# Two-product slots of a fused attention kernel: the output projection between the two query products

## The chip, the cores and the metric

One core of a Trainium2 chip runs the whole program. The metric is the device time of one execution in microseconds (us). The kernel before took 607.66 us, the median of 3 runs (607.61 to 608.68). The profiled execution, from which all rows below come, took 608.34 us; its span from the first to the last instruction is 606.4 us.

## The reference, cut to what matters

Eight batch rows of 128 positions and width 512 pass through grouped-query cross attention (32 query heads, 8 key-value heads of 128) and then a feed-forward layer with LoRA experts, all in float32:

```
q = (layernorm(x) @ Wq + bq).reshape(B, L, NKV, G, HDIM)
k_, v_ = split(ctx @ Wkv + bkv)
scores = einsum('blkgd,bmkd->bkglm', q, k) * scale
attn = softmax(scores)
o = einsum('bkglm,bmkd->blkgd', attn, v)
x = x + o @ Wo + bo
x = x + ffn(layernorm(x))
```

The change lies in the attention part. Its order of work is changed and nothing that is computed.

## The kernel before, in words

**Units and slots.** The attention runs over 64 units. Unit u is key-value head g = u // 8 with batch row b = u % 8. Each engine runs a loop over slots u from -8 to 65, and each slot holds parts of several units, so that the engines work on neighbouring units side by side. "w" below is u % 8, the place of a slot in its group of eight.

**TensorE (PE) in slot u.** The loop at L1296 issues, in this order: `scores(u+3)` (L1171, eight float32 matmul passes of 128 columns), the slot's query products `product(g, i)` (L1153, six matmuls of 512 columns each), the attention `attend(u+1)` (L1188, three matmuls) and the output projection `project(u)` (L1198, twelve matmuls, three for each of four heads). Each value is split into a high and a low part, so that one exact product is three matmuls: high with high, high with low, low with high.

**Which slots have two products.** The query projection of the next head is done by 14 products per head (pairs a and b, each with products 1 to 7). `NEXT_SLOTS` puts two of them into slots w = 0 to 5 and one into w = 6 and 7; for the last head (`LAST_SLOTS`) there are two in slots 48 to 52 and one in 53 to 56. So 41 slots have two products (0 to 5, 8 to 13, and so on to 40 to 45, and 48 to 52) and 16 have one. `projects_first(u)` (L283) chooses between two orders: with one product, projection ahead of attention; with two, attention ahead of projection, which then ends the slot.

**What the two products of a slot are.** Products 1, 6, 7 and 4 go through `qx_ps` and are taken over by ScalarE (`store_qx`, L697); products 2, 5 and 3 go through `qy_ps` and are taken over by VectorE (`store_qy`, L966). By `NEXT_ORDER` the second product of a slot is a2 in w = 0, b2 in w = 1, b6 in w = 2, b7 in w = 3, b4 in w = 4, b5 in w = 5. VectorE takes the second product of w = 0, 1 and 5; ScalarE that of w = 2, 3 and 4.

**VectorE (DVE) in slot u** works strictly down the list at L1052: `pt_low(u+1)` (low part of the probabilities), `maxes(u+3)`, the slot's `store_qy`, `normalise(u+3)` (a reciprocal and a multiply), `turn_blocks(u+3)` (transpose), `ot_low(u+1)` (low part of the attended values, L953), then `add_y(u)` (adds the projection to y, L959). In slots that project first, `add_y(u)` stands ahead of `ot_low(u+1)`.

**ScalarE (ACT) in slot u** (L794): `store_pt(u+1)`, in w = 0 the high parts of Wo for heads 2 and 3, `exps(u+3)`, the slot's `store_qx`, `store_ot(u+1)` (L730, high part of the attended values), the high parts of query weights for seven products later, and in w = 7 the high parts of Wo for heads 0 and 1.

**GpSimd (POOL) in slot u** (L597): in w = 0 the low parts of Wo for heads 2 and 3, then the low parts of the query weights, and in w = 7 the low parts of Wo for heads 0 and 1. `low_o` (L560) writes `wo_lo`.

**Waits that the change touches.** `project(u)` waits for `ot_low(u)`, for `add_y(u-1)`, and, in w = 0, ahead of each head for its `wo_lo`. `attend(u+1)` waits for `pt_low(u+1)` and `ot_low(u)`. `scores` of the first unit of a head waits for the `store_qx` of product b4 (L1176), which stands in the slot before it.

**The DMA queue (SP)** moves the probabilities of each unit out and back in another order (`swap_blocks`, L367) after `turn_blocks`, and loads weights. Its order is written out and has no part in the change.

Of the kernel before, what the change touches and what calls it, by code (L numbers as in the profile page):

```python
# [78 lines left out]
def x_count(g, pair, prod):  # L79
    return X_GROUP * g + [k for k in ORDER[g] if k[1] in SUM_X].index((pair, prod)) + 1  # L80


def y_count(g, pair, prod):
    return Y_GROUP * g + [k for k in ORDER[g] if k[1] not in SUM_X].index((pair, prod)) + 1


def slot_products(u):

    return IN_SLOT.get(u, [])


def build(nc, x, ctx_t, wq, wk, wv, wo, bq, bk, bv, bo, w_base, b_base, lora_a, lora_b,
          router_w, router_b, prior, active, out):
    stack = ExitStack()
    with stack:
# [175 lines left out]
        def job_freed(bank, before=len(JOBS)):  # L271

            kind, m = JOBS[max(n for n in range(before) if JOB_BANK[n] == bank)]
            return (vlo_stored if kind == "v" else k_stored), m + 1

        def ffn_batches(u):
            turn, mix = u - (UNITS - B + 1), u - (UNITS - B + 2)
            return (turn if 0 <= turn < B else None), (mix if 0 <= mix < B else None)

        def unit(u):  # L280
            return 0 <= u < UNITS

        def projects_first(u):  # L283

            return u <= LAST and len(slot_products(u)) < 2

        def by_head(raw):

# [6 lines left out]
        LAST = UNITS - B  # L295
# [812 lines left out]
        def _(pe):  # L1108
            def three(dst, terms, start=True, stop=True, onto=False):

                n = len(terms)
                for i, (s_hi, s_lo, m_hi, m_lo) in enumerate(terms):
                    nc.tensor.matmul(dst, s_hi, m_hi, start=start and i == 0, stop=False, skip_group_check=onto)  # L1113
                    nc.tensor.matmul(dst, s_hi, m_lo, start=False, stop=False, skip_group_check=onto)  # L1114
                    ins = nc.tensor.matmul(dst, s_lo, m_hi, start=False, stop=stop and i == n - 1, skip_group_check=onto)  # L1115
                return ins
# [36 lines left out]
            def product(g, i):  # L1153

                pair, prod = ORDER[g][i]
                k, n = PAIR[pair], NQ * g + i
                pe.wait_ge(wq_lo_done, n + 1)
                if prod == 1 and g:
                    pe.wait_ge(qx_stored, x_count(g - 1, pair, 4))
                if prod in (6, 7, 4):  # L1160
                    pe.wait_ge(qx_stored, x_count(g, pair, {6: 1, 7: 6, 4: 7}[prod]))
                if prod == 2 and g:
                    pe.wait_ge(qy_stored, y_count(g - 1, pair, 3))
                if prod in (5, 3):
                    pe.wait_ge(qy_stored, y_count(g, pair, {5: 2, 3: 5}[prod]))
                bank = qx_ps[:, k, :] if prod in SUM_X else qy_ps[:, k, :]
                s, blk = n % RING, X_BLOCK[prod]
                three(bank, [(wq_hi[:, s, c, :], wq_lo[:, s, c, :], xn_hi[:, blk, c, :], xn_lo[:, blk, c, :])
                             for c in range(2)], start=prod in (1, 2, 5), onto=prod in (6, 7, 4, 3)).then_inc(q_done, 1)

            def scores(v):  # L1171

                g, b = divmod(v, B)
                if b == 0:
                    pe.wait_ge(k_in[g % 2], 16 * (g // 2 + 1))
                    pe.wait_ge(qx_stored, x_count(g, "b", 4))  # L1176
                    pe.wait_ge(qy_stored, y_count(g, "b", 2))
                if b == 4:
                    pe.wait_ge(qy_stored, y_count(g, "b", 3))
                pe.wait_ge(exped, v - 1) if v >= 2 else pe.wait_ge(*job_freed(v))  # L1180
                cols = slice((b % 4) * P, (b % 4 + 1) * P)
                for h in range(H):
                    q = q_one[:, h, cols] if b < 4 else q_two[g % 2][:, h, cols]
                    ins = nc.tensor.matmul(score_ps[:, v % 2, h * P:(h + 1) * P], q, k_t[g % 2][:, b * P:(b + 1) * P],  # L1184
                                           start=True, stop=True)
                ins.then_inc(scored, 1)

            def attend(t):  # L1188

                g, b = divmod(t, B)  # L1190
                if b == 0:
                    pe.wait_ge(v_in[g % 2], 32 * (g // 2 + 1))
                pe.wait_ge(ptlo_stored, t + 1)
                pe.wait_ge(otlo_stored, t) if t else pe.wait_ge(*job_freed(2))
                three(att_ps[:, :], [(v_hi[g % 2][:, b, :], v_lo[g % 2][:, b, :], pt_hi[:, :], pt_lo[:, :])]
                      ).then_inc(attended, 1)

            def project(u):  # L1198

                g, b = divmod(u, B)  # L1200
                par = u % 2
                pe.wait_ge(otlo_stored, u + 1)
                pe.wait_ge(y_added, u) if u else pe.wait_ge(*job_freed(3))
                for h in range(H):
                    if b == 0:
                        pe.wait_ge(wo_lo_done, H * g + h + 1)
                    cols = slice(h * P, (h + 1) * P)
                    for i, (s, m) in enumerate(((ot_hi, wo_hi), (ot_hi, wo_lo), (ot_lo, wo_hi))):
                        ins = nc.tensor.matmul(out_ps[:, :], s[:, par, cols], m[:, h, :],  # L1209
                                               start=(h == 0 and i == 0), stop=(h == H - 1 and i == 2))  # L1210
                    ins.then_inc(projected, 1)
# [19 lines left out]
            def turn_x2(b):  # L1231
                pe.wait_ge(rows_normed, B + b + 1)
                if b:
                    pe.wait_ge(x2lo_stored, b)
                else:
                    pe.wait_ge(qx_stored, X_GROUP * G)
                turn_rows(norm_y[:, b % 2, :], qx_ps[:, 0, :])
# [29 lines left out]
            def turn_za(b):  # L1267
                pe.wait_ge(gate_step, 5 * (b + 1))
                nc.tensor.matmul(qx_ps[0:STACK, 1, 0:P], za[:, :, :, :].rearrange("p s e r -> p (s e r)"), ident[:, :],
                                 start=True, stop=True).then_inc(za_turned, 1)  # L1270

            def base_high(b):

                pe.wait_ge(wo_lo_done, H * (G + 1))
                pe.wait_ge(bsel_stored, 1)
                if b >= 2:
                    pe.wait_ge(out_added, b - 1)
                pe.wait_ge(x2hi_stored, b + 1)
                for c in range(C):
                    for m in (wb_hi, wb_lo):  # L1280
                        nc.tensor.matmul(qy_ps[:, b % 2, :], x2_hi[b % 2][:, c, :], m[:, c, :],
                                         start=(c == 0 and m is wb_hi), stop=False)

            def base_low(b):

                pe.wait_ge(x2lo_stored, b + 1)
                for c in range(C):
                    nc.tensor.matmul(qy_ps[:, b % 2, :], x2_lo[b % 2][:, c, :], wb_hi[:, c, :],
                                     start=False, stop=False)
# [6 lines left out]
            for u in ALL_SLOTS:  # L1296
                turn, mix = ffn_batches(u)
                if unit(u + 3):
                    scores(u + 3)
                if mix is not None:  # L1300
                    base_high(mix)
                    if unit(u + 3):
                        turn_za(mix)
                    if turn is not None and u >= UNITS:
                        turn_x2(turn)
                    base_low(mix)
                    if not unit(u + 3):
                        turn_za(mix)
                for g, i in slot_products(u):
                    product(g, i)  # L1310
                for n in LATE_JOBS.get(u, ()):
                    job(n)
                if unit(u) and projects_first(u):
                    project(u)
                if unit(u + 1):
                    attend(u + 1)
                if mix is not None:
                    lora_out(mix)
                if turn is not None and u < UNITS:
                    turn_x2(turn)  # L1320
                if unit(u) and not projects_first(u):
                    project(u)
                if u == LAST:
                    lora_weights()
                if u == LAST + 1:
                    lora_select()
                if turn is not None:
                    lora_in(turn)
# [46 lines left out]
```

## Time and profile before

| | us |
|---|---|
| median of 3 runs | 607.66 |
| profiled execution | 608.34 |
| its span | 606.4 |
| PE busy | 583.8 (96%) |
| DVE busy | 385.2 (64%) |
| ACT busy | 323.6 (53%) |
| POOL busy | 255.7 (42%) |

A matmul's row spans its whole passage through the array, and matmuls overlap; so the spacing of starts tells what PE does with its time, and a busy PE is only one without a gap that the profile can show. The mean granted TensorE clock is 0.991 of full speed.

### The profile page before, as it was taken

The page shows a single profiled execution, that of the slowest core. Times are in us where ns is not written, and L with a number is a line of the kernel's source. Part 1 is how long each engine was busy: PE and PEld are TensorE (multiplying, and loading weights), DVE is VectorE, ACT ScalarE, POOL GpSimd, SP SyncE. Part 2 cuts the span into 40 slices and gives each one's busy share as a digit, 9 for nine tenths or more (in the row PEclk, how much of TensorE's full clock was granted, in tenths as well). Part 3 has the DMA queues.
Part 4 walks back from the last instruction along what each step waited for, and adds up shares of the span by engine and source line. Part 5 has one row for each costly group of instructions (what it writes and reads, how often), then busy time and mean ns, then how long its engine had stood idle before and what let it go on. Part 6 is the DMA issues. An engine that isn't in the chain of part 4 may idle for free.

```text
span 606.4 us, 9035 instructions
## 1 busy us (share of the span) xinstructions
PE 583.8 (96%) x2822; PEld 479.2 (79%) x2822; DVE 385.2 (64%) x671; ACT 323.6 (53%) x971; POOL 255.7 (42%) x276
## 2 busy tenths in 40 slices
PE   7999999989998999999999999999999999888996
PEld 6888888878886888788788878887887888666775
DVE  3465511466776677667666767766677667777854
ACT  5254566465746655564656476566645655633321
POOL 2357677353746262434525153633345200621221
PEclk9999999989998999999999999999999999899999
DMA  8965665466544544464465446545644445422310
GB/s 292 341 201 158 197 190 186 125 188 207 161 136 138 144 142 115 139 181 115 139 156 144 145 114 185 145 112 147 177 115 141 117 114 139 126 51 53 97 44 35
DMA packets 86606, 88.74 MB, mean 146 GB/s; under 512 B 8720, under 2 KB 59920, under 8 KB 86560
## 3 DMA queue, kind: packets, MB, share of 16 engines
q1 hardware_dynamic: 86560, 88.17, 49.7%
q8 instruction: 23, 0.38, 0.3%
q14 instruction: 23, 0.19, 0.1%
HBM read 56.68 MB, written 31.46 MB: 145 GB/s over the span
## 4 chain that ended last, share of the span: by engine, by line
PE 75%; DVE 8%; POOL 7%; ACT 5%; issue 3%; DMA 1%; SPq 0%; ACTq 0%; DVEq 0%
PE out_ps L1209 24%; PE score_ps L1184 7%; POOL wo_lo L493 6%; PE qx_ps L1113 4%; PE qx_ps L1115 4%; PE qx_ps L1114 4%; PE att_ps L1113 3%; PE att_ps L1115 3%; PE att_ps L1114 3%; PE qy_ps L1113 3%; PE qy_ps L1115 2%; PE qy_ps L1114 2%; ACT prob L719 2%; PE score_ps L1113 2%; PE score_ps L1114 2%
## 5 line engine op out<-in xcount | busy, mean ns | idle before, releaser
L719 ACT ACTIVATE prob<-score_ps,neg_max 128x128 f32<-128x128 f32 x256 | 90.5, 365 | 141.9 <-DVE neg_max L929 141.9
L493 POOL TENSOR_TENSOR wq_lo<-sum_q,wq_hi 128x256 fp32r<-128x256 f32 x64 | 49.9, 786 | 163.4 <-ACT wq_hi L628 163.2
L1209 PE MATMUL out_ps<-wo_hi,ot_hi 128*128 128x512 f32 x256 | 103.6, 405 | 5.0 <-POOL wo_lo L493 4.7
L1209 PE MATMUL out_ps<-wo_hi,ot_lo 128*128 128x512 f32 x256 | 100.8, 394 | 0.0
L1209 PE MATMUL out_ps<-wo_lo,ot_hi 128*128 128x512 f32 x256 | 100.1, 391 | 0.0
L870 DVE TENSOR_TENSOR pt_lo<-pt_raw,pt_hi 128x512 fp32r<-128x512 f32 x64 | 54.6, 854 | 19.0 <-ACT pt_hi L628 18.5
L1209 PEld LDWEIGHTS out_ps<-wo_hi,ot_hi 128*128 128x128 f32 x256 | 48.3, 189 | 21.4 <-POOL wo_lo L493 11.0
L732 ACT ACTIVATE ot_hi<-att_ps,bias_v 128x512 fp32r<-128x512 f32 x64 | 44.9, 701 | 34.2 <-PE att_ps L1115 34.1
L493 POOL TENSOR_TENSOR wq_lo<-raw_q,wq_hi 128x256 fp32r<-128x256 f32 x48 | 38.5, 807 | 57.8 <-ACT wq_hi L628 57.8
L1209 PEld LDWEIGHTS out_ps<-wo_hi,ot_lo 128*128 128x128 f32 x256 | 48.3, 189 | 11.4
L1209 PEld LDWEIGHTS out_ps<-wo_lo,ot_hi 128*128 128x128 f32 x256 | 48.5, 189 | 10.1
L964 DVE TENSOR_TENSOR y<-out_ps,y 128x512 f32<-128x512 f32 x64 | 43.6, 682 | 19.2 <-PE out_ps L1209 19.1
L493 POOL TENSOR_TENSOR wo_lo<-raw_o,wo_hi 128x512 fp32r<-128x512 f32 x32 | 43.9, 1397 | 26.3 <-ACT wo_hi L628 26.3
L1113 PE MATMUL qx_ps<-xn_hi,wq_hi 128*128 128x512 f32 x128 | 53.6, 419 | 0.0
L942 DVE TENSOR_TENSOR prob<-prob,inv_sum 128x512 f32<-128x512 f32 x64 | 51.0, 798 | 2.2
L719 ACT ACTIVATION_READ_ACCUMULATOR prob<-score_ps,neg_max 128x1 f32 x256 | 52.0, 203 | 0.0
L955 DVE SCALAR_TENSOR_TENSOR ot_lo<-att_ps,bias_v,ot_hi 128x512 fp32r<-128x512 f32 x64 | 46.9, 733 | 7.8 <-ACT ot_hi L732 6.1
L1115 PE MATMUL qx_ps<-xn_hi,wq_lo 128*128 128x512 f32 x128 | 50.4, 394 | 0.0
L1114 PE MATMUL qx_ps<-xn_lo,wq_hi 128*128 128x512 f32 x128 | 50.0, 391 | 0.0
L950 DVE STREAM_TRANSPOSE turned<-prob 128x512 f32<-128x512 f32 x64 | 45.5, 711 | 3.6 <-DMA pt_kept<-turned 1.5
L929 DVE TENSOR_REDUCE neg_max<-score_ps 128x4 f32<-128x512 f32 x64 | 43.6, 681 | 2.1 <-PE score_ps L1184 2.1
L628 ACT ACTIVATE pt_hi<-pt_raw 128x512 fp32r<-128x512 f32 x64 | 40.9, 639 | 4.5 <-DMA pt_raw<-pt_kept 4.2
(182 smaller groups left out, 1256.1 us busy)
## 6 DMA issues: line engine op xcount, KB each, us to landing
pt_kept<-turned SPq DMA_DIRECT2D x256, 64.0 KB, 1.8
pt_raw<-pt_kept SPq DMA_DIRECT2D x64, 256.0 KB, 2.7
raw_q<-in_wq SPq DMA_DIRECT2D x32, 256.0 KB, 3.5
raw_o<-in_wo SPq DMA_DIRECT2D x32, 256.0 KB, 3.5
vhi_kept<-vst_hi SPq DMA_DIRECT2D x16, 256.0 KB, 3.2
vlo_kept<-vst_lo SPq DMA_DIRECT2D x16, 256.0 KB, 3.2
k_kept<-kst SPq DMA_DIRECT2D x16, 256.0 KB, 3.1
ctx_raw<-in_ctx_t SPq DMA_DIRECT2D x8, 256.0 KB, 5.2
```

The source lines that it names most:

```text
L493: return nc.gpsimd.tensor_tensor(dst, a, b, ALU.subtract)
L719: last = nc.scalar.activation(prob[:, h, :], score_ps[:, par, h * P:(h + 1) * P], ACT.Exp, bias=neg_max[:, par, h:h + 1], accum_out=exp_su ...
L732: nc.scalar.activation(ot_hi[:, t % 2, :], att_ps[:, :], ACT.Identity, bias=bias_v[:, t // B:t // B + 1]).then_inc(othi_stored, 1)
L870: return nc.vector.tensor_tensor(dst, a, b, ALU.subtract)
L929: nc.vector.tensor_reduce(neg_max[:, u % 2, :], score_ps[:, u % 2, :].rearrange("p (h m) -> p h m", h=H), AX_X, ALU.max, negate=True).then ...
L942: nc.vector.tensor_tensor(prob[:, :, :], prob[:, :, :], inv_sum[:, par, :].unsqueeze(2).to_broadcast([P, H, P]), ALU.mult).then_inc(normed, 1)
L950: nc.vector.transpose(turned_32[:, :, :, :].rearrange("p c h i -> p h c i"), prob[:, :, :].rearrange("p h (c j) -> p h c j", c=H)).then_in ...
L955: nc.vector.scalar_tensor_tensor(ot_lo[:, t % 2, :], att_ps[:, :], bias_v[:, t // B:t // B + 1], ot_hi[:, t % 2, :].bitcast(F32), ALU.add, ...
L1113: nc.tensor.matmul(dst, s_hi, m_hi, start=start and i == 0, stop=False, skip_group_check=onto)
L1114: nc.tensor.matmul(dst, s_hi, m_lo, start=False, stop=False, skip_group_check=onto)
L1115: ins = nc.tensor.matmul(dst, s_lo, m_hi, start=False, stop=stop and i == n - 1, skip_group_check=onto)
L1209: ins = nc.tensor.matmul(out_ps[:, :], s[:, par, cols], m[:, h, :], start=(h == 0 and i == 0), stop=(h == H - 1 and i == 2))
```

## The change

`projects_first` now holds for every slot up to `LAST` (56). On PE, a slot with two products issues the first product, then `project(u)`, then the second product, then `attend(u+1)`. On DVE, `add_y(u)` stands ahead of `ot_low(u+1)` in these slots too. Slots with one product keep their order, as do ACT, POOL and SP everywhere. No instruction is added or removed.

```diff
         def projects_first(u):
 
-            return u <= LAST and len(slot_products(u)) < 2
+            return u <= LAST
...
-                for g, i in slot_products(u):
+                here = slot_products(u)
+                middle = 1 if unit(u) and projects_first(u) else len(here)
+                for g, i in here[:middle]:
                     product(g, i)
                 for n in LATE_JOBS.get(u, ()):
                     job(n)
                 if unit(u) and projects_first(u):
                     project(u)
+                for g, i in here[middle:]:
+                    product(g, i)
                 if unit(u + 1):
                     attend(u + 1)
```

## Rows read from the trace of the kernel before

**Rows 1.** The page: the span, and the chain that ended last by engine.
```profile
span 606.4 us, 9035 instructions
...
PE 75%; DVE 8%; POOL 7%; ACT 5%; issue 3%; DMA 1%; SPq 0%; ACTq 0%; DVEq 0%
```

**Rows 2.** Windows: stretch, length, busy us (instructions) by engine, granted clock, DMA.
```profile
301.00:356.10 55.10, 54.72 (x269) 45.19 (x269) 37.94 (x61) 32.21 (x107) 22.93 (x27) 1.00 0.52 144
```

**Rows 3.** Timeline of PE, slot 25: start us, us, engine line op, [idle before].
```profile
246.59 1.05 PE L1184 MATMUL score_ps<-k_even,q_two_even 128*128 128x128 f32 x8
247.39 0.47 PE L1113 MATMUL qx_ps<-xn_hi,wq_hi 128*128 128x512 f32 x1
...
248.86 0.40 PE L1113 MATMUL qy_ps<-xn_hi,wq_hi 128*128 128x512 f32 x1
...
250.24 0.39 PE L1113 MATMUL att_ps<-pt_hi,v_hi_even 128*128 128x512 f32 x1
...
250.93 0.40 PE L1209 MATMUL out_ps<-wo_hi,ot_hi 128*128 128x512 f32 x1
...
253.68 1.05 PE L1184 MATMUL score_ps<-k_even,q_two_even 128*128 128x128 f32 x8
```

**Rows 4.** Timeline of PE, slot 24 (w = 0).
```profile
238.28 1.05 PE L1184 MATMUL score_ps<-k_even,q_one 128*128 128x128 f32 x8
...
242.14 0.50 PE L1113 MATMUL att_ps<-pt_hi,v_hi_even 128*128 128x512 f32 x1
...
244.53 0.50 PE L1209 MATMUL out_ps<-wo_hi,ot_hi 128*128 128x512 f32 x1
...
245.78 0.50 PE L1209 MATMUL out_ps<-wo_hi,ot_hi 128*128 128x512 f32 x1 [0.28 <-POOL wo_lo L493]
```

**Rows 5.** Timeline of POOL: the low parts of Wo around slots 0 and 24.
```profile
125.16 5.42 POOL L493 TENSOR_TENSOR wo_lo<-raw_o,wo_hi 128x512 fp32r<-128x512 f32 x4
...
240.25 5.48 POOL L493 TENSOR_TENSOR wo_lo<-raw_o,wo_hi 128x512 fp32r<-128x512 f32 x4
```

**Rows 6.** Timeline of PE, slot 0, and the start of slot 1.
```profile
128.26 0.78 PE L1113 MATMUL att_ps<-pt_hi,v_hi_even 128*128 128x512 f32 x1 [2.06 <-DVE pt_lo L870]
...
133.38 1.05 PE L1184 MATMUL score_ps<-k_even,q_two_even 128*128 128x128 f32 x8
```

**Rows 7.** Timeline of DVE, slots 29 and 31: from the second product to `ot_lo`.
```profile
278.76 0.69 DVE L978 SCALAR_TENSOR_TENSOR q_two_odd<-qy_ps,q_two_odd 128x512 f32<-128x512 f32 x1 [0.67 <-PE qy_ps L1115]
...
280.30 0.71 DVE L950 STREAM_TRANSPOSE turned<-prob 128x512 f32<-128x512 f32 x1
...
294.03 0.65 DVE L964 TENSOR_TENSOR y<-out_ps,y 128x512 f32<-128x512 f32 x1
294.60 0.73 DVE L955 SCALAR_TENSOR_TENSOR ot_lo<-att_ps,bias_v,ot_hi 128x512 fp32r<-128x512 f32 x1
```

**Rows 8.** Timeline, one-product slots 22 and 23: last `attend` matmul, `ot_low`, projection.
```profile
232.34 0.39 PE L1115 MATMUL att_ps<-pt_hi,v_lo_odd 128*128 128x512 f32 x1
...
233.48 0.75 DVE L955 SCALAR_TENSOR_TENSOR ot_lo<-att_ps,bias_v,ot_hi 128x512 fp32r<-128x512 f32 x1 [0.71 <-ACT ot_hi L732]
...
234.83 0.39 PE L1209 MATMUL out_ps<-wo_hi,ot_hi 128*128 128x512 f32 x1
```

**Rows 9.** Timeline of ACT, slot 28 (w = 4): two `store_qx`, a4 and b4.
```profile
271.90 1.28 ACT L710 ACTIVATE q_one<-qx_ps,bias_q 128x512 f32<-128x512 f32 x2
```

**Rows 10.** Windows around the end of slot 8 and in slot 24, as in rows 2.
```profile
186.20:189.60 3.40, 1.85 (x7) 0.97 (x6) 2.62 (x4) 2.44 (x6) 3.40 (x4) 1.00 0.47 167
189.60:193.20 3.60, 3.60 (x14) 3.19 (x13) 3.60 (x5) 0.00 (x0) 2.45 (x3) 0.53 0.35 73
242.00:246.60 4.60, 4.20 (x17) 2.79 (x17) 2.33 (x6) 3.86 (x14) 4.56 (x4) 1.00 0.52 171
```

**Rows 11.** Timeline of PE, slots 8 and 9: last `wo_lo` waits, scores, second product.
```profile
187.79 0.50 PE L1209 MATMUL out_ps<-wo_hi,ot_hi 128*128 128x512 f32 x1 [1.26 <-POOL wo_lo L493]
...
189.91 1.91 PE L1184 MATMUL score_ps<-k_odd,q_two_odd 128*128 128x128 f32 x8
...
193.72 0.39 PE L1113 MATMUL qy_ps<-xn_hi,wq_hi 128*128 128x512 f32 x1
```

## The prediction

> **What bounds the kernel now.** I read the page first: the chain that ended last is 75% PE, and POOL holds 7% of it [rows 1]. Then the windows, one per group of eight slots: in a group PE shows 54.72 us busy of 55.10 at the full clock [rows 2]. The reader is to see that this stretch has next to nothing to win: what a new order can give is at most the small rest. The timeline of PE says it more sharply. In slot 25 the scores take 0.80 us, the first product 1.47, the second 1.38, the attention 0.69, the projection 2.75 (differences of starts), 7.09 us in all without a gap [rows 3]. A slot with one product is 7.09 - 1.38 = 5.71. Six of 7.09 and two of 5.71 make 53.96 us; a group takes 55.1, so some 1.2 us of a group is waiting. It lies in w = 0, where PE waits for the low parts of Wo and a little for `pt_low`: in slot 24 the scores start at 238.28, the attention at 242.14 where 0.80 + 1.47 + 1.38 would give 241.93, and the third and fourth head of the projection at 244.53 and 245.78 [rows 4]. POOL writes the four low parts back to back from 240.25 to 245.73, 1.37 us each [rows 5]. So PE bounds nearly all slots, and POOL's chain sets the end of each w = 0.
>
> In my sums a slot begins at 0 with its first score matmul. The nominal new order is: first product at 0.80, projection 2.27, second product 5.02, attention 6.40, end 7.09. A result can be read 0.16 us after the next start (0.39 for a matmul [rows 3] less 0.23 spacing).
>
> **Step 1: the projection of w = 0 moves ahead of work that covered POOL.** It is asked for at 2.27 instead of 4.3. POOL's chain hangs on the end of slot 7, whose order is unchanged (attention, `store_ot`, high parts, low parts), so relative to the start of the slot it stays: the four low parts are done at 3.34, 4.71, 6.08 and 7.45 [rows 4, 5]. The fourth head can start no earlier than before, 7.50. Before, the slot ended with it, 0.81 later. Now the second product and the attention still follow: 1.38 + 0.69 = 2.07 us more. This holds for slots 8, 16, 24, 32, 40 and 48: six times 2.06 (the starts rounded), 12.4 us. The bounds of one: 1.7 if POOL, with DVE idle beside it, runs each part about 0.1 faster than its 1.37; 2.4 if it is delayed by as much. In slot 0 the attention stood waiting 2.06 us for `pt_low` until 128.26, and the scores of slot 1 came at 133.38 [rows 6]; the last low part is done at 125.16 + 5.42 = 130.58 [rows 5], so the new order ends at 130.63 + 0.81 + 2.07 = 133.5. I take +0.1 (from -0.5 to +1.5). Slot 56 has one product and is unchanged.
>
> **Step 2: VectorE is held by the second product.** In w = 0, 1 and 5 that product is DVE's. DVE stands at `store_qy` until it ends, and queued behind are the reciprocal, the multiply, the transpose, `add_y(u)` and `ot_low(u+1)`. The product used to end 2.75 us of projection earlier in a slot; now it is followed only by 0.69 of attention, and the next projection has moved up to 2.27 in its slot. From the start of `store_qy` to that of the transpose there are 280.30 - 278.76 = 1.54 us, to the next instruction 0.63, from `add_y` to `ot_low` 0.57, and `ot_low` takes 0.73 [rows 7]: 3.47, with 0.04 to start and 0.05 to reach PE 3.56 after the result. From the same result PE needs 0.69 + 0.80 + 1.47 - 0.16 = 2.80 to the next projection. PE waits 0.77, and a matmul after a wait costs 0.11 more (0.50 against 0.39 in the fourth head [rows 4]): 0.88. Bounds 0.5 and 1.3, by a DVE instruction of about 0.4 to either side. It happens after w = 0 and w = 1 for seven groups, and after w = 5 for six (slot 53 has one product): 20 times 0.88, 17.6 us. `pt_low(u+2)` also comes later, at about 2.9 in the next slot; it is done near 3.6 and the attention is asked for above 6, so that costs nothing. If that cover went, each microsecond past 6 would be one.
>
> **Step 3: where ScalarE takes the second product** (w = 2, 3, 4) DVE has done its chain before. The end of the attention sets `ot_low`: in the one-product slots it is ready 233.48 + 0.75 = 234.23 for a projection at 234.83, 0.6 of slack [rows 8]. The new slots have the same distance, 2.27 us of scores and product, with 0.3 to 0.6 of slack. I take 0, from 0 to 0.2 in 18 slots.
>
> **Step 4: b4.** `scores` of a head's first unit opens w = 5 (and slot 53). It waits for the `store_qx` of b4, now the second product of w = 4, ready at 6.56; two of these took 1.28 [rows 9], one about 0.70, so 7.27 and 0.05 to PE against 7.09: 0.24, with the 0.11 of a restart 0.35, seven times: 2.4 us (from 0 to 5).
>
> **Step 5: SP, POOL and the rest.** in w = 0 `turn_blocks` waits for the second product like the rest of DVE's list and ends near 12.1 of its slot (9.84 + 1.58 + 0.71), and its DMAs start so much later. The probabilities are wanted two slots on, near 19.7 (10.4 + 8.0 + 1.3); for the way out and back I estimate 6 us, so they land near 18. Only after w = 5 is there hardly slack, 0 to 0.3, and attention is asked for 3 us later. Query weights are made seven products ahead, some three slots; ACT and POOL make them at the end of the slot, 3 us later than now, which the distance covers. If it did not, every product would wait for POOL. I take 0. The gain side: the 0.21 before the attention in w = 0 is already within step 1, as it counts from the fourth head.
>
> **Step 6: the granted clock.** In slot 8 PE waited 1.26 us for the third low part and again shortly for the fourth [rows 11], and the next stretch was granted 0.53 (the lower level, 1.2 GHz, for nearly all of it); in slot 24, with shorter waits, it stayed 1.00, 2.4 GHz [rows 10]. That low stretch cost 193.72 - 189.91 = 3.81 from the scores to the second product, against 248.86 - 246.59 = 2.27: 1.54 us [rows 3, 11]. The new w = 0 waits longer than either: about 1.1, 0.55, 0.7 and 0.45 before the four heads. So I expect the fall in each. Part of it lies in POOL's chain or, after the second product, under step 2's wait, where it costs nothing; I take half, 0.8, in six slots, less the 1.54 that slot 9 pays now: +3.3 (from -1.5 to +9).
>
> The Trainium skill weighs the other way here. Its page "TensorE: Matmul & The Clock Gate", section "Why this matters for your kernels", has the clock fall when PE lies idle for a few microseconds between bursts, which none of these waits is. By it step 6 is 0. The trace does not agree in slot 8, where 1.26 us was the longest wait ahead of the fall.
>
> **The sum.** 12.4 + 0.1 + 17.6 + 2.4 + 3.3 = 35.8 us. All of it is time of PE, and what follows the last of these slots starts from PE's slots, so it reaches the end in full. Against the profiled execution's 608.34 that is 644.1; that execution stands 0.7 above the median of the runs, so I forecast 643.4 us.
>
> **The rivals.**
> - *The same waits, but the clock stays up.* For it: slot 24. Against it: slot 8. The sum is 32.5, the time 640.2.
> - *Only w = 0 pays.* DVE's order would have to cost nothing, because its work after `store_qy` overlaps more than starts show. For it: DVE is 64% busy and has idle time in every slot. Against it: idle time ahead of `store_qy` does not help what is queued behind. 12.5 + 3.3 = 15.8, the time 623.5.
> - *The clock falls again in w = 1 and 2*, whose waits of 0.77 follow each other. For it: they come right behind w = 0. Against it: slot 24 held its clock. One more low stretch per group, 7 x 1.54 = 10.8, and the full price in w = 0, 6 x 0.74 = 4.4: 51.0, the time 658.6.
> - *Not slower.* The projection in the middle covers the attention's wait for `pt_low`: 0.21 + 0.11 in six slots and 2.06 in slot 0, 4.0 us gained, the time 603.7, if POOL's fourth part were ready when the fourth head is asked for, at 2.27 + 3 x 0.69 = 4.3 of the slot. It decides at 4.3 against the 7.45 of the trace. It would need that chain to start 3 us sooner, and nothing that I find in the order of slot 7 moves.
>
> **How the numbers follow.** Forecast 0.48; clock stays 0.24; only w = 0 pays 0.14; clock falls again 0.09; not slower 0.05 (0.03 of it faster by over 0.2%, 0.02 within). Runs of this kernel can tell about 0.2%, 1.2 us, from no change. Slower by more: 0.95. The range takes in the first three cases with their bounds, from 620 us to 656, which leaves out the last two.
>
> **What would show it.** In a w = 0 slot after slot 8: PE idle ahead of the projection for POOL, four times, and the slot about 10.4 us long instead of 8.3. In w = 1, 2 and 6: PE idle some 0.8 us ahead of the projection, released by DVE's `ot_lo`, with the `store_qy` of DVE waiting for PE in the slot before. In w = 5 a short wait of the scores. In w = 3 and 4 slots of 7.09 still. A group of 55.1 us should take about 60. It is wrong if `ot_lo` is never waited for, if the low parts of Wo come earlier in their slot, or if stretches of lower clock stand outside w = 0.

## The result and the profile after

The changed kernel took 642.16 us (median of 4 runs, 641.22 to 646.87) against 607.63 for the kernel before on the same chip: a ratio of 1.058, 95% interval 1.053 to 1.063, 34.5 us slower. The profiled execution took 642.76 us, 34.4 more than the profiled one of before.

A correction of names first, which changes no number. The rows ahead of the prediction call the slot that starts at 238.28 slot 24; counted from slot 0 at 122.41 it is slot 16. So slots 24, 25, 28, 29 and 31 there are slots 16, 17, 20, 21 and 23, and the one-product slots 22 and 23 of rows 8 are 14 and 15. Their places w in the group are as stated. Below, slots carry their true numbers.

The page and one window row answer rows 1 and 2. The window is group 24 to 31; its columns are the length, then busy time with instructions for PE, weight loads, DVE, ACT and POOL, then granted clock, DMA share and GB/s.

```profile
span 640.8 us, 9035 instructions
...
PE 591.7 (92%) x2822; PEld 474.4 (74%) x2822; DVE 386.9 (60%) x671; ACT 329.4 (51%) x971; POOL 249.1 (39%) x276
```

```profile
308.00:368.20 60.20, 56.06 (x269) 44.78 (x268) 38.45 (x63) 33.15 (x106) 22.09 (x26) 1.00 0.47 131
```

The instructions are the same 9035. A group takes 60.2 us instead of 55.1, at the full clock in both, so PE is not slower. It is idle for 4.1 us of the group (60.20 less 56.06) instead of 0.4, which is 3.8 of the 5.1 us. The other 1.3 are counted as busy: beside a wait a matmul's row of 0.39 no longer overlaps the next one, which otherwise starts after 0.23. The waits of that group say for whom (total us, times, longest):

```profile
PEld out_ps L1209 <- DVE ot_lo L955: 3.1, 3, 1.0
PEld out_ps L1209 <- POOL wo_lo L493: 2.5, 3, 1.1
...
PE out_ps L1209 <- POOL wo_lo L493: 2.2, 4, 1.0
...
PE out_ps L1209 <- DVE ot_lo L955: 1.8, 3, 0.6
```

Three waits for `ot_lo` and four for `wo_lo`: the two kinds that steps 1 and 2 name. In the attention part before, PE waited for no `ot_lo`. A weight load waits along with its matmul, so the two kinds of row are not to be added.

The slot is the unit in which all of this can be read. The distance from one slot's first score matmul to the next, in us, read from PE's timelines:

```
                w=0    w=1   w=2   w=3   w=4   w=5   w=6   w=7
before, u=0    10.97  7.08  7.08  7.16  7.08  7.09  5.71  5.71
before, u=8     9.62  8.62  7.08  7.08  7.08  7.08  5.71  5.72
before, u=24    8.31  7.08  7.08  7.08  7.08  7.08  5.72  5.71
after,  u=0    11.10  8.01  8.00  7.09  7.39  7.16  6.63  6.57
after,  u=8    11.57  7.95  7.95  7.10  7.39  7.16  6.62  5.71
after,  u=24   10.34  8.00  8.00  7.09  7.39  7.16  6.58  5.67
after,  u=32   10.98  7.96  7.96  7.09  7.39  7.17  6.61  5.72
```

From slot 0 to slot 56 the kernel before takes 390.3 us and the changed one 423.1: 32.8 of the 34.4. Another 1.8 lie ahead of slot 0 (122.41 against 124.18), where no instruction differs; over all kernels of this study slot 0 starts between 122.4 and 124.3, in either order of PE, so I take this for a difference between executions.

**In w = 0** (slot 24 after, against rows 4 and 5) the projection stands ahead of the second product and is met by POOL's chain at each head:

```profile
308.01 1.05 PE L1184 MATMUL score_ps<-k_odd,q_one 128*128 128x128 f32 x8
...
311.40 0.47 PE L1209 MATMUL out_ps<-wo_hi,ot_hi 128*128 128x512 f32 x1 [0.95 <-POOL wo_lo L493]
...
313.00 0.50 PE L1209 MATMUL out_ps<-wo_hi,ot_hi 128*128 128x512 f32 x1 [0.67 <-POOL wo_lo L493]
...
314.24 0.50 PE L1209 MATMUL out_ps<-wo_hi,ot_hi 128*128 128x512 f32 x1 [0.28 <-POOL wo_lo L493]
...
315.47 0.49 PE L1209 MATMUL out_ps<-wo_hi,ot_hi 128*128 128x512 f32 x1 [0.27 <-POOL wo_lo L493]
...
316.27 0.40 PE L1113 MATMUL qy_ps<-xn_hi,wq_hi 128*128 128x512 f32 x1
...
318.35 1.05 PE L1184 MATMUL score_ps<-k_odd,q_two_odd 128*128 128x128 f32 x8
```

```profile
309.99 5.43 POOL L493 TENSOR_TENSOR wo_lo<-raw_o,wo_hi 128x512 fp32r<-128x512 f32 x4
```

POOL starts 1.98 into the slot, as before (1.97), and the fourth head starts 7.46 in (before 7.50). What follows it, 2.08 us of second product and attention, is the loss. That only the start of the chain and what follows it count is put to the test by e5 and e6 below.

**In w = 1 and 2** DVE is the one that is late. Its timeline, from the second product of slot 24 on, and PE's answer:

```profile
317.86 0.69 DVE L978 SCALAR_TENSOR_TENSOR q_one<-qy_ps,q_first 128x512 f32<-128x512 f32 x1 [5.45 <-PE qy_ps L1115]
318.47 0.17 DVE L940 RECIPROCAL inv_sum<-exp_sum 128x4 f32<-128x4 f32 x1
318.67 0.69 DVE L942 TENSOR_TENSOR prob<-prob,inv_sum 128x512 f32<-128x512 f32 x1
319.40 0.71 DVE L950 STREAM_TRANSPOSE turned<-prob 128x512 f32<-128x512 f32 x1
320.03 0.65 DVE L964 TENSOR_TENSOR y<-out_ps,y 128x512 f32<-128x512 f32 x1
320.61 0.73 DVE L955 SCALAR_TENSOR_TENSOR ot_lo<-att_ps,bias_v,ot_hi 128x512 fp32r<-128x512 f32 x1
```

```profile
321.39 0.50 PE L1209 MATMUL out_ps<-wo_hi,ot_hi 128*128 128x512 f32 x1 [0.61 <-DVE ot_lo L955]
```

DVE stood idle for 5.45 us and then had five more instructions to do in a row behind `store_qy` before PE could go on. From the start of `store_qy` to the end of `ot_lo` it is 3.48 us (the prediction had 3.47 from rows 7), and PE starts the projection 3.04 into its slot instead of at 2.27.

**In w = 5** the scores wait for ScalarE's copy of b4, which ends at 348.74 (slot 28 after):

```profile
348.05 0.69 ACT L710 ACTIVATE q_one<-qx_ps,bias_q 128x512 f32<-128x512 f32 x1 [0.61 <-PE qx_ps L1115]
```

```profile
348.30 0.40 PE L1115 MATMUL att_ps<-pt_hi,v_lo_odd 128*128 128x512 f32 x1
348.83 1.13 PE L1184 MATMUL score_ps<-k_even,q_one 128*128 128x128 f32 x8
```

The copy ends at 348.74 and the scores start at 348.83, 0.53 after the last attention matmul; without a wait it is 0.23. The profile names no releaser for these scores; e4 below tests the reading by itself.

### The profile page after: what moved, and what is told of

It is laid out like the page before. It is cut to its first block and busy times, and to the rows that moved or that the text cites. A ratio compares the mean times of both kernels' runs of the same rounds, so it can differ in the third digit from the quotient of the medians.

```text
span 640.8 us, 9035 instructions
## 1 busy us (share of the span) xinstructions
PE 591.7 (92%) x2822; PEld 474.4 (74%) x2822; DVE 386.9 (60%) x671; ACT 329.4 (51%) x971; POOL 249.1 (39%) x276
## 5 line engine op out<-in xcount | busy, mean ns | idle before, releaser
L1209 PE MATMUL out_ps<-wo_hi,ot_hi 128*128 128x512 f32 x256 | 106.9, 418 | 31.3 <-POOL wo_lo L493 18.6
L493 POOL TENSOR_TENSOR wq_lo<-sum_q,wq_hi 128x256 fp32r<-128x256 f32 x64 | 47.1, 743 | 192.4 <-ACT wq_hi L628 192.4
L870 DVE TENSOR_TENSOR pt_lo<-pt_raw,pt_hi 128x512 fp32r<-128x512 f32 x64 | 60.2, 941 | 25.2 <-ACT pt_hi L628 25.1
L493 POOL TENSOR_TENSOR wq_lo<-raw_q,wq_hi 128x256 fp32r<-128x256 f32 x48 | 35.4, 744 | 71.2 <-ACT wq_hi L628 71.2
L978 DVE SCALAR_TENSOR_TENSOR q_one<-qy_ps,q_first 128x512 f32<-128x512 f32 x16 | 11.1, 692 | 67.1 <-PE qy_ps L1115 67.1
L964 DVE TENSOR_TENSOR y<-out_ps,y 128x512 f32<-128x512 f32 x64 | 42.0, 656 | 1.9 <-PE out_ps L1209 1.9
```

Source lines behind the costliest of these rows:

```text
L493: return nc.gpsimd.tensor_tensor(dst, a, b, ALU.subtract)
L870: return nc.vector.tensor_tensor(dst, a, b, ALU.subtract)
```

## The experiments

### The places in w = 0 and in VectorE's list, apart and together

All edits are to the changed kernel, whose slots are chosen by one line. e1 gives the slots of w = 0 their old order back:

```diff
-            return u <= LAST
+            return u <= LAST and (len(slot_products(u)) < 2 or u % B != 0)
```

> The changed kernel, but slots with w = 0 keep the order of before (both products, attention, projection). Theory: four places cost, and this takes away two of them, the late fourth head in w = 0 (13 us over seven slots as the trace of after has it) and the wait for ot_lo in w = 1 that follows from the second product of w = 0 (7 x 0.87 = 6.1 us): 642.2 - 19.3 = about 623 us. The slots w = 2 and w = 6 still take 7.95 and 6.58. Rival (only the POOL chain of w = 0 pays, the waits for ot_lo being a by-product of it): 608 to 611 us, and w = 2 and 6 are back at 7.08 and 5.71.

Measured: 624.14 us beside 608.86 for before (ratio 1.026, interval 1.023 to 1.029). Slot 24 takes 8.33, slot 25 7.09, slots 26 and 30 still 7.95 and 6.58. The change costs 15.3 us here; the theory had 15.3 (622.9 less 607.6), the rival up to 3. The early projection of w = 0 is one cost, and the wait for `ot_lo` in w = 1 goes with it; the other waits stand by themselves.

e2 leaves the order of PE as it is and moves one instruction of DVE, the `store_qy` of a slot's second product where that product is DVE's (`held`):

```diff
-                for g, i in slot_products(u):
-                    if ORDER[g][i][1] not in SUM_X:
-                        store_qy(g, i)
+                mine = [(g, i) for g, i in slot_products(u) if ORDER[g][i][1] not in SUM_X]
+                held = mine[-1:] if len(slot_products(u)) == 2 and slot_products(u)[1] in mine and unit(u) else []
+                for g, i in mine[:len(mine) - len(held)]:
+                    store_qy(g, i)
...
                 if unit(u) and projects_first(u):
                     add_y(u)
+                for g, i in held:
+                    store_qy(g, i)
                 if unit(u + 1):
                     ot_low(u + 1)
```

> The changed kernel, but on VectorE the store_qy of a slot's second product stands behind add_y(u), just ahead of ot_low(u+1), instead of ahead of normalise(u+3). Theory: the waits for ot_lo in w = 1, 2 and 6 come from this one place in VectorE's list; they go, 20 x 0.87 and one more in slot 7: 642.2 - 18 = about 624 us, with w = 1 and 2 at 7.1 and w = 6 at 5.7, and w = 0 still at 10.3. Rival (the projection in the middle is asked for too soon whatever VectorE's order is, because ScalarE's store_ot is late): no change, 642 us.

Measured: 628.36 us, ratio 1.032 (1.029 to 1.035), 19.5 above before where 16.6 were expected. By slots the theory holds at the places that it names: w = 1, 2 and 6 are at 7.09, 7.10 and 5.71, w = 0 at 10.35 to 10.40 from slot 16 on. So the waits of w = 1, 2 and 6 came from the place of `store_qy` in DVE's list, and not from ScalarE. Two things are over that I had not expected. One is the granted clock: in the profiled execution slots 0 and 8 took 13.30 and 13.60 us, at 0.74 and 0.87, where the changed kernel had 11.10 and 11.57 at the full clock. These are 4.2 us that no list of VectorE's accounts for. The other is a wait in w = 7, which takes 6.20 to 6.25 instead of 5.71 in six groups, 3.0 us. Slot 31 of that kernel:

```profile
297.19 0.69 ACT L732 ACTIVATE ot_hi<-att_ps,bias_v 128x512 fp32r<-128x512 f32 x1 [0.51 <-PE att_ps L1118]
```

```profile
293.33 1.21 DVE L870 TENSOR_TENSOR pt_lo<-pt_raw,pt_hi 128x512 fp32r<-128x512 f32 x1 [0.31 <-ACT pt_hi L628]
294.46 0.68 DVE L929 TENSOR_REDUCE neg_max<-score_ps 128x4 f32<-128x512 f32 x1
295.06 0.68 DVE L978 SCALAR_TENSOR_TENSOR q_two_odd<-qy_ps,q_two_odd 128x512 f32<-128x512 f32 x1
296.71 0.18 DVE L940 RECIPROCAL inv_sum<-exp_sum 128x4 f32<-128x4 f32 x1 [0.97 <-ACT prob L719]
...
298.86 0.73 DVE L955 SCALAR_TENSOR_TENSOR ot_lo<-att_ps,bias_v,ot_hi 128x512 fp32r<-128x512 f32 x1
```

```profile
299.65 0.50 PE L1212 MATMUL out_ps<-wo_hi,ot_hi 128*128 128x512 f32 x1 [0.22 <-DVE ot_lo L955]
```

`ot_hi` is ready at 297.88 and could be taken up, but DVE comes to `ot_lo` at 298.86, since its round began late and its slot has only 5.71 us. `pt_lo` takes 1.21 us here, beside POOL's work at 293.25 to 293.99; over the attention part of this kernel it took 0.68 where POOL was idle and up to 1.6 where it was not. In the changed kernel `pt_lo` of that slot takes 0.67, and yet DVE comes to `ot_lo` later, 7.9 us after slot 30 begins against 7.6 here; slot 30 is 0.87 longer there, and that makes room for it. One wait hid the next.

e3 holds both edits.

> Both edits of e1 and e2 in the changed kernel. Theory: only the wait of the scores for the query of product b4 is left, 7 x 0.38 = 2.7 us: 610.3 us, w = 5 beginning 0.3 us late. Rival (new order costs something of its own in each of the 34 slots that still have it, 0.2 us by a restart of the array): 607.6 + 7 = 615 us or more.

Measured: 615.14 us, ratio 1.011 (1.009 to 1.014), 6.3 above before, where 2.7 were expected. By slots: w = 4 and 5 give 0.39 a group, as the theory has it; w = 7 gives 0.50 in six groups as in e2; w = 1 gives 0.21 in five. They sum to 6.8. In the profiled execution slot 8 takes 0.4 more besides, and the low clock that slot 9 paid before, 1.5 us, is gone: from slot 0 to slot 56 it takes 5.7 more than before. The 34 slots do not pay a price of their own: w = 2 and 3 are at 7.09. The expectation was off by the places in w = 7 and w = 1. The one in w = 7 is a wait for `ot_lo` as in e2. In w = 1 the profile names no releaser: `add_y` of slot 24 ends at 306.43, and the projection starts at 306.57 where 306.44 was its turn.

### One slot at a time, in the kernel before

e4 and e7 use the same line as e1 with `u % B == 4` and `u % B in (2, 3)`, e8 with `u % B == 0`.

> The kernel before, with the new order in w = 4 slots alone (seven slots). Theory: the second product of w = 4 is b4, whose copy by ScalarE opens the scores of w = 5: 607.6 + 7 x 0.38 = 610.3 us. Rival (that wait is a consequence of the other late slots, and alone it is covered): 607.6 us, within 0.2%.

Measured: 612.82 us (610.24 to 614.36, 7 runs) beside 608.86, ratio 1.0057 (1.0035 to 1.0078). The profile has w = 4 at 7.39 and w = 5 at 7.18 in every group, 0.41 x 7 = 2.9 us; the median is 4.0 above before, and the interval, 2.1 to 4.7 us, holds 2.9 and excludes the rival's 1.2. What the rest of the 4.0 is the slots do not show: other differences of that execution, mostly of the granted clock in slots 0, 9 and 57, are as large. The wait for b4 stands by itself.

> The kernel before with the new order in w = 2 and 3 alone, where ScalarE takes the second product. Theory: VectorE's chain is done in time and PE is full, so nothing is won or lost: 607.6 us within 0.2%. Rival A (every slot with the new order costs a little): 610 us or more. Rival B (the new order wins a little where nothing is late): under 606 us.

Measured: 608.84 us beside 608.34, ratio 1.0014 (1.0003 to 1.0024). Slots w = 2 and 3 take 7.09 or 7.10 against 7.08, but for slot 34 with 7.30. Of the new order itself there is at most 0.02 us a slot in the others. Both rivals fall: where no one is late, it neither costs nor wins.

> The kernel before with the new order in w = 0 alone (slots 0, 8, ..., 48). Theory: w = 0 is 2.0 longer in six of them (slot 0 the same), and w = 1 waits 0.87 for ot_lo behind it in seven, less the 1.5 us of low clock that slot 9 pays before: 607.6 + 12.2 + 6.1 - 1.5 = 624.4 us. Rival of the prediction's step 6 (the clock falls in each of the six): 5 us more, 629 us.

Measured: 625.87 us (623.80 to 626.27) beside 608.34, ratio 1.029 (1.027 to 1.031). The number came near, and not for the reason stated. w = 0 costs its 2.04 (10.35 in slots 16, 24 and 40), but w = 1 takes 7.16 to 7.22 and not 7.95 (slot 9, which waits 0.78 for a `pt_lo`, takes 8.11): there the projection stands at the end of the slot again, and `ot_lo` is not asked for early. With e1 this shows that the wait needs both, the second product late in one slot and the projection early in the next. In its place the clock fell in two slots of w = 0 (13.28 in slot 8, 11.00 in slot 48). The window over slot 8's chain:

```profile
186.60:193.40 6.80, 5.52 (x14) 3.75 (x15) 0.00 (x0) 1.38 (x7) 3.50 (x3) 0.53 0.33 113
```

### The chain of POOL, moved

The last two kernels leave the order of PE alone and start Wo's split sooner in w = 7: ScalarE makes the two high parts ahead of `store_ot`, POOL the two low parts ahead of `low_q`.

```diff
                     low_o(g, 2)
                     low_o(g, 3)
+                if w == 7 and 0 <= g < G - 1:
+                    for h in range(2):
+                        low_o(g + 1, h)
                 for g_, i in slot_products(u):
...
+                if w == 7 and 0 <= g < G - 1:
+                    for h in range(2):
+                        high_o(g + 1, h)
                 if unit(u + 1):
                     store_ot(u + 1)
```

Their old places at the end of the slot stay for u = -1 alone.

> The same edit in the changed kernel. Theory (in w = 0 the new order is bounded by GpSimd's chain, and what follows the fourth head is added in full): the fourth low part is done near 5.9 instead of 7.45, w = 0 falls from 10.3 to 8.9 and slot 56 loses 1.7: 642.2 - 11 = about 631 us, with the waits for ot_lo in w = 1, 2 and 6 as they were. Rival (the length of w = 0 is set by VectorE or ScalarE, which the second product holds): 642 us.

Measured in the changed kernel: 636.92 us, ratio 1.047 (1.045 to 1.049) to before, which is 28.6 us above before where the changed kernel is 34.5 above: 6 us less and not 11. In slots 32, 40 and 48 w = 0 takes 8.97 to 9.01, near the 8.9 of the theory; slots 24 and 16 take 9.77 and 10.39, and slot 8 takes 12.08, with part of it at the low clock (0.86 granted). w = 1, 2 and 6 stayed at 7.95, 8.0 and 6.62. Slot 24 shows why the gain is uneven:

```profile
307.69 2.75 POOL L493 TENSOR_TENSOR wo_lo<-raw_o,wo_hi 128x512 fp32r<-128x512 f32 x2 [4.13 <-ACT wo_hi L631]
310.41 1.19 POOL L493 TENSOR_TENSOR wq_lo<-sum_q,wq_hi 128x256 fp32r<-128x256 f32 x1
311.56 2.50 POOL L493 TENSOR_TENSOR wo_lo<-raw_o,wo_hi 128x512 fp32r<-128x512 f32 x2
```

The first part begins 0.46 into the slot that starts at 307.23 and not before it, so the fourth is done at 6.83. ScalarE's timeline of slot 23 has the reason:

```profile
303.58 0.64 ACT L631 ACTIVATE pt_hi<-pt_raw 128x512 fp32r<-128x512 f32 x1 [0.85 <-DMA pt_raw<-pt_kept]
...
306.97 1.16 ACT L631 ACTIVATE wo_hi<-raw_o 128x512 fp32r<-128x512 f32 x2
```

The probabilities of the next unit land late, ScalarE waits for them, and `maxes`, `exps` and with them Wo's high parts follow. This wait is 1.56 in slot 15 and 0.85 in slot 23, and there is none in slots 31, 39 and 47. The `turn_blocks` of that unit is held by the second product in w = 5 of every group, which takes the slack away; what differs is the transfer out, for which the load back waits. From the issue of the first part out to that of the load back it is 5.03 us for the unit of slot 15, 4.31 for that of slot 23 and 3.16 for that of slot 31. Why it took longer for the first two the runs do not show. Step 5 had given this transfer 0 to 0.3 of slack and let it cost nothing, which holds only while nothing urgent stands behind `exps`. The length of w = 0 moves with the chain, which speaks against the rival; the size of the gain was overestimated.

> The kernel before with Wo's first two heads split earlier in w = 7: on ScalarE the two high parts stand ahead of store_ot(u+1), on GpSimd the two low parts ahead of that slot's low_q. Theory (the only waits of PE left in the kernel before are for this chain in w = 0 and what they do to the granted clock): the four low parts end 2 us sooner in w = 0, at 5.9 of the slot where the fourth head is asked for at 6.4, so w = 0 falls from 8.3 to 7.4, slot 8 and 9 lose 2 and 1.5, slot 56 loses 1.7: about 10 us faster, 598 us. Rival (store_ot and the query weights come late for it, and give it back): within 1 us of before.

Measured in the kernel before: 600.07 us (598.98 to 600.24) beside 608.34, ratio 0.9865 (0.9848 to 0.9882), faster than both kernels: 8.3 us gained where the theory had 10. Slots 16 to 48 of w = 0 are at 7.08, the length of every other two-product slot:

```profile
289.35 2.74 POOL L493 TENSOR_TENSOR wo_lo<-raw_o,wo_hi 128x512 fp32r<-128x512 f32 x2 [3.30 <-ACT wo_hi L631]
292.04 1.21 POOL L493 TENSOR_TENSOR wq_lo<-sum_q,wq_hi 128x256 fp32r<-128x256 f32 x1
293.20 2.56 POOL L493 TENSOR_TENSOR wo_lo<-raw_o,wo_hi 128x512 fp32r<-128x512 f32 x2
```

```profile
289.75 1.05 PE L1190 MATMUL score_ps<-k_odd,q_one 128*128 128x128 f32 x8
...
294.08 0.40 PE L1215 MATMUL out_ps<-wo_hi,ot_hi 128*128 128x512 f32 x1
...
296.15 0.39 PE L1215 MATMUL out_ps<-wo_hi,ot_hi 128*128 128x512 f32 x1
...
296.83 1.05 PE L1190 MATMUL score_ps<-k_odd,q_two_odd 128*128 128x128 f32 x8
```

The low parts are done at 295.76, and the fourth head asks at 296.15. Slot 8 falls to 8.10 and slot 56 to 9.50, and slot 9 is at the full clock; slot 57, at a granted clock of 0.67, gives 1.9 us back. What the w = 0 slots of the kernel before had to win was here, in the place of one helper's work, and not in PE's order.

## Why the prediction came out right, and the step that missed

The forecast was 643.4 us for 642.16 measured. Between slots 0 and 56 the sum was 35.8 us and the trace has 32.8; 1.8 us ahead of slot 0 that belong to no step, and 0.2 less behind slot 56, bring the executions to 34.4. So part of the close hit is luck: a step that was 4.2 us too high is made good by others that were 1.3 too low together and by the late start of 1.8. One step missed.

- **Step 1, w = 0 (12.4 and 0.1).** The six slots gained 64.20 - 51.19 = 13.0 us. Of that 0.64 in slot 32 is clock, leaving 12.4; slot 0 gained 0.13. e1 and e8 show it by itself, e6 and e5 that POOL's chain sets it. Right for the six slots. Slot 0 has the right number with a part that was overlooked: rows 6 show its first attention matmul at 0.78 us instead of 0.39, and the window from there on was granted 0.51:

```profile
128.26:130.00 1.74, 1.74 (x4) 1.45 (x5) 0.55 (x1) 1.16 (x7) 1.74 (x2) 0.51 0.79 198
```

e1 and e4, with the same order of PE in slot 0 and the full clock, took 9.41 and 9.42 us for it and not 10.97. So the new order costs some 1.7 us there, and 1.6 of them were hidden by a low stretch that the kernel before had and the changed one had not.

- **Step 2, DVE held by the second product (17.6).** w = 1 gained 6.2 (leaving aside the low clock that slot 9 lost), w = 2 6.2 and w = 6 5.3: 17.7 us in the 20 places. A place more, w = 7 of the first group, gave 0.9; `pt_lo` took 1.60 us in slot 6, and DVE was late behind it. e2 shows that it is the place of `store_qy`. Right.
- **Step 3, w = 3 and 4 (0).** 7.09 and no wait in w = 3; w = 4 is step 4's. e7 has 0.02 a slot. Right for these. The slack of 0.3 to 0.6 was not there in w = 7, as e2 and e3 brought out; in the changed kernel w = 6 hid it.
- **Step 4, b4 (2.4).** w = 4 gained 2.2, w = 5 and slot 53 0.6: 2.7 us. Right; the term was 0.3 small.
- **Step 5, DMAs and weights (0).** No wait of PE for a transfer or for `wq_lo` is among the waits of the group shown. Nearly right for the changed kernel. The thin place after w = 5 was met once, in slot 15:

```profile
244.65 0.63 ACT L628 ACTIVATE pt_hi<-pt_raw 128x512 fp32r<-128x512 f32 x1 [1.58 <-DMA pt_raw<-pt_kept]
```

POOL's chain then starts 2.23 into slot 16 instead of 1.98, and slot 16 takes 10.61 where 24, 40 and 48 take 10.34 to 10.36: 0.3 us, which the sum above has under step 1. In e6 the same wait cost more.

- **Step 6, the granted clock (+3.3).** Wrong, in sign. I expected a fall in each of six slots at 0.8. In the profiled execution it fell in one, slot 32, for 0.64 us; with the 1.54 that slot 9 no longer pays the term is -0.9 (with slot 0's 1.6 it would be -2.5). The premise was that the new w = 0 waits longer than slot 8 did. In slots 16 to 48 no single wait is longer than 0.96, against 1.26 there. Four heads with waits of 0.95, 0.67, 0.28 and 0.27 kept 1.00 in slot 24. The window around the fall in slot 32:

```profile
372.00:377.00 5.00, 4.34 (x12) 2.62 (x11) 0.65 (x2) 2.11 (x10) 3.66 (x3) 0.66 0.46 159
```

Slot 32 had the same waits as slot 24 ahead of its first two heads (0.96 and 0.66), and the one fell and the other did not. The step carried one slot over to six. Over the profiled executions of all ten kernels the clock fell in or right behind slot 8 in five of the nine that waited over 1.2 us there (before, e1, e2, e6, e8; not in after, e3, e4, e7). In the slots w = 0 from 16 to 48 with the new order it fell in two of twenty (slot 32 of after, slot 48 of e8; none in e2 and e6), and with the old order in none of thirty. So a fall was fairly likely in slot 8, and rare in the five slots to which I carried it.

**The rivals.** "The same waits, but the clock stays up" gave 640.2, with 32.5 us as its sum; the slots have 32.8. It is the case that came true but for one fall, though its own sum left out the 1.54 that slot 9 then saves (31.0 with it), and the forecast's number was met with the help of a late start. "Only w = 0 pays" (623.5) falls with the waits in w = 1, 2 and 6 and with e1, where 15.3 us stay without a changed w = 0; "the clock falls again in w = 1 and 2" falls with the full clock of these slots. "Not slower" would need POOL's fourth part at 4.3 of the slot; it came at 7.41. Even e5's earlier chain has it at 6.0.

The rule of the Trainium skill, page "TensorE: Matmul & The Clock Gate", section "Why this matters for your kernels", spoke for no fall; the trace of after agrees in slots 0 to 24, 40 and 48, where waits of 0.2 to 1.7 us cost no clock, and does not in slot 32 (0.66 granted with no wait over 0.96).

## What to carry to other kernels

Where one engine is busy through a whole slot, a new order of its work has nothing to win (e7) and can lose: look for each result that moves later, find what stands behind its consumer in that engine's list, and lay the chain beside the next request. An order that suits slots where ScalarE takes a result need not suit those where VectorE does. The little time that such a kernel still has is in the waits that the trace names; here starting one helper's work 2.4 us sooner gave 8 us, and moving the main engine's cost 34.

## What the runs showed of the hardware that I had not expected

The granted clock of PE did not repeat between equal slots or equal executions. Four executions of the changed kernel have mean clocks of 0.994, 0.997, 0.996 and 0.983 and spans of 640.8, 639.6, 639.3 and 644.9 us: some 5 us lie between them, and the slowest has the lowest clock. In slot 8, with 1.50 us as the longest wait, the changed kernel kept the full clock and e2, with the same waits ahead of the first three heads, did not. Slot 24 kept it with waits of 0.95, 0.67, 0.28 and 0.27, and slot 32 lost it after 0.96 and 0.66. What decides it the runs do not show.
